# First chunk's score maxima taken by blocks of keys behind the feed-forward, with reordered helpers around them and a new prelude

## The chip, the core and the metric

The kernel runs on one NeuronCore of a Trainium2 chip. The engines named below are TensorE (PE, matmuls; PEld is its weight load), VectorE (DVE), ScalarE (ACT), GpSimd (POOL) and SyncE (SP, which here only issues DMAs). Each has its own instruction queue, worked through in order, and they meet at semaphores. The metric is the device time of one execution in microseconds; lower is better.

## What is computed

A small transformer block in float32 on x of 2048 tokens by 128 features, four residual parts one after the other:

```python
x = x + attn_a(layernorm(x))     # 16 heads; softmax over a D x D matrix of each head
x = x + ffn(layernorm(x))        # top-2 of 8 low-rank experts added to wi, relu, wo
x = x + attn_b(layernorm(x))     # 8 heads of 32, keys and values through a rank-64 latent,
                                 # softmax over all 2048 keys
x = x + ffn(layernorm(x))        # same weights again
```

`attn_a` folds into one 128x128 matrix: the heads' query-key products need only h^T h, so the kernel computes that Gram matrix, softmaxes it blockwise and multiplies h by the resulting `mix`. `attn_b` has true 2048x2048 scores for each of 8 heads. Their factors are large, so the kernel subtracts each query's maximum over all keys before exponentiating.

## The kernel before

**Tiling.** Tokens are in 4 blocks (`NB`) of 512, each of 4 tiles of 128. The work runs in stages.

**Prelude** (lines 887 to 924 of the PE program): layernorm 1 of four blocks on ACT and DVE; on PE, for each block, four transposes of h (L883) and four Gram products (L895); then the chain of small products that ends in `mix` (L900, L902, DVE L701 to L705 with an Exp on ACT, L915, L917). Between them PE builds the two experts' effective first weights (L907, L908; `wh`, `wl` are their high and low float16 halves) and the joined key and value weights `wkv` (L912). L923 multiplies h by `mix`, block by block.

**Feed-forward** (L997 to L1003): 16 items, four for a block. `hidden(i)` is six float16 matmuls (L939), ACT takes two relus (L467, L468), DVE combines them (L662), `down(i)` is four float32 matmuls (L949). Items i+2 of `hidden` stand ahead of item i of `down`. Finished blocks are worked on in the gaps: each instruction sequence has a `behind(i)`, and `slot(b, n) = 4(b+1)+n` says at which item step n of block b stands: add and statistics 0, variance 1, scale 2, transposes 3, keys projection 4 (L955), high and low halves 5. `high_half` (L461) and `low_half` (L656) are the float16 halves of the next feed-forward input.

**First stacks.** Scores are exact to float16 triples: rows of `Ks` and `Qs` hold high, low and high halves, stacked by DMAs of 32 rows a head. SP issues eight DMAs a block for high halves (L194), POOL four for low halves (L198). The blocks come in the order keys 0, queries 0, keys 1, 2, 3.

**Maxima of the first chunk** (L1047 to L1070). A chunk is 4 heads by 512 queries. PE computes 128x512 scores into pairs of PSUM banks 4..7 (L1026) and DVE takes their row maxima (L766, one instruction a pair); at most two pairs are in flight. `WIDE` = 38 pairs are done this way, 32 for chunk 0 and 6 for chunk 1. `part_of_maximum` orders them: for chunk 0, keys 0 and 1 for all 16 query tiles, then keys 2 and 3. Ahead of the first pair PE waits for the stacks of keys 0, queries 0 and keys 1. `beside(a)` are 19 further projections (11 float32 projections L955, 8 pairs of values L1042), one after some of the pairs 14 to 36; ACT copies them (L529, L532, L536), POOL subtracts (L405) and issues more stacks.

**Attention** (128 steps, 16 key tiles for each of 8 chunks): by step four scores (L1014, Qs against Ks), four Exps (L543), four weighted sums (L1102), and PE and DVE also compute the next chunks' maxima. Every four steps POOL adds four tiles of probabilities (L423, L427) over the first `GP = 512 - RAW` columns of each head, and PE sums the rest, `RAW` = 96 columns, from the tiles themselves (L1123) and the added part from `bsum` (L1119). In the last 16 steps DVE adds instead (`sum_block`, L804), PE projects the attention result of blocks 0 and 1 (L1140, `OUT_STEPS`), POOL normalises their tiles (L385) and PE transposes them (L883) in steps 117 and 118 (`TURN_STEPS`).

**Final feed-forward**: 16 items like the first, and four DMAs out.

Of the kernel before, what the change touches and what calls it, by code (L numbers as in the profile page):

```python
# [6 lines left out]
def build(nc, x_in, a_wqT, a_wkT, a_wv, a_woT, b_wqT, b_wd, b_wkT, b_wvT, b_woT,  # L7
# [4 lines left out]
    P = 128  # L12
    N, D = x_in.shape
    TT = N // P
    BK = 512
# [31 lines left out]
    with ctx:  # L47
# [70 lines left out]
        WKV = 2  # L118
# [44 lines left out]
        SLOTS = slot(NB - 1, HALVES) + 1  # L163

        def blocks_at(i, n):
            return [b for b in range(NB) if slot(b, n) == i]
# [11 lines left out]
        N_AUX, AUX_FROM = len(AUX) + KB // 2, 14  # L178
# [73 lines left out]
        RAW = 96  # L252
# [27 lines left out]
        OUT_STEPS, TURN_STEPS = (STEPS - 16, STEPS - 15, STEPS - 3), (STEPS - 11, STEPS - 10)  # L280
# [69 lines left out]
        def _(gp):  # L350
# [50 lines left out]
            low_rows(NB)  # L401
            for a, (g, n, b) in enumerate(AUX):
                cols = slice(b * BK, (b + 1) * BK)
# [33 lines left out]
        def _(act):  # L437
# [46 lines left out]
            for e in range(E2):  # L484
                act.wait_ge(s_weffp, e + 1)
                act.copy(wh[:, e, :], ps[:, 6 + e, :]).then_inc(s_wh, 1)
            act.wait_ge(s_wkvp, 1)
            act.copy(wkv, ps[:, WKV, :]).then_inc(s_wkv, 1)


            root(1, 1, 0, 1)
            normalise(1, 0, 1, range(2, TB))
            high_half(1, 0, TR)
            root(1, 2, 1, 2)
            normalise(1, 1, 2)
            act.wait_ge(s_sign, 1)
            relus(0)
            relus(1)
# [28 lines left out]
            for a, (g, n, b) in enumerate(AUX):  # L527
                act.wait_ge(s_aux, a + 1)
                act.copy(high[g][:, n, b * BK:(b + 1) * BK], ps[:, a % 4, :])  # L529
                if a >= 2:  # L530
                    act.wait_ge(s_lo1, a - 1)
                act.copy(full[:, a % 2, :], ps[:, a % 4, :]).then_inc(s_auxc, 1)  # L532
            for v in range(KB // 2):
                a = len(AUX) + v
                act.wait_ge(s_aux, a + 1)
# [682 lines left out]
```

## Time and profile before

| | us |
|---|---|
| median of 3 runs | 570.76 |
| lowest, highest | 569.8, 571.66 |
| the profiled execution's own time | 572.86 |
| its span, first to last instruction | 571.1 |

| engine | busy us | share |
|---|---|---|
| PE | 524.2 | 92% |
| DVE | 432.2 | 76% |
| POOL | 387.6 | 68% |
| ACT | 365.6 | 64% |

The span falls into the prelude (0 to 33 us), the first feed-forward (to 82), the maxima of the first chunk (to 141), attention (to 523) and the final feed-forward. The busy shares are means over these; each stage has to be read by its own waits.

### The profile page before, as it was taken

To read this page: it belongs to the slowest core of one execution; us is meant where nothing else is said; L and a number is where in the kernel's file an instruction comes from. 1 tells how busy PE (TensorE), PEld (TensorE's weight loads), DVE (VectorE), ACT (ScalarE), POOL (GpSimd) and SP (SyncE) were. 2 spreads that over 40 slices of the span, in tenths; PEclk is the share of its full clock that TensorE was granted. 3 is DMA by queue.
4 is the path that set the end of the run, shared out by engine and by line. 5 is a ranking of instruction groups with operands and counts; after the bars stand their busy time and mean duration, and the time that the engine had idled before them with its cause. 6 is when DMAs were issued, how large, how long until landed. Compare 5 with 4: busy or idle time off the path is not lost.

```text
span 571.1 us, 16104 instructions
## 1 busy us (share of the span) xinstructions
PE 524.2 (92%) x6776; PEld 269.5 (47%) x6776; DVE 432.2 (76%) x782; ACT 365.6 (64%) x700; POOL 387.6 (68%) x197
## 2 busy tenths in 40 slices
PE   3878966898999999999999999999999999799887
PEld 3645642244354554455455445445545535234565
DVE  5347447898988888887888878888888863888653
ACT  5454531255876777776777777777677777497353
POOL 4103252294799999999999999999999997600110
PEclk9979996799999999999999999999999999799999
DMA  6000031165000004002200400400130040030011
GB/s 186 2 0 2 9 75 29 28 170 135 2 4 2 3 3 21 6 3 9 16 4 3 23 3 3 22 4 3 8 18 4 2 22 3 4 18 1 2 38 37
DMA packets 20778, 13.23 MB, mean 23 GB/s; under 512 B 9986, under 2 KB 18434, under 8 KB 20706
## 3 DMA queue, kind: packets, MB, share of 16 engines
q1 hardware_dynamic: 17810, 8.53, 11.8%
q0 software_dynamic: 1504, 2.82, 1.9%
q8 instruction: 53, 0.87, 0.6%
q10 hardware_dynamic: 1392, 0.85, 0.5%
q14 instruction: 19, 0.16, 0.1%
HBM read 2.59 MB, written 1.05 MB: 6 GB/s over the span
## 4 chain that ended last, share of the span: by engine, by line
PE 64%; DVE 11%; POOL 8%; SPq 5%; ACT 5%; issue 3%; DMA 3%; ACTq 0%; DVEq 0%; POOLq 0%
PE ps L1014 28%; PE ps L1102 15%; DVE mpart L766 6%; PE ps L939 5%; PE ps L1119 4%; PE ps L1123 3%; SPq L194 3%; PE ps L949 3%; POOL bsum L427 3%; ACT prob L543 2%; POOL wide L385 2%; PE ps L883 1%; SPq L321 1%; PE ps L955 1%; POOL bsum L423 1%
## 5 line engine op out<-in xcount | busy, mean ns | idle before, releaser
L766 DVE TENSOR_REDUCE mpart<-ps 128x1 f32<-128x512 f32 (+1 forms) x474 | 315.1, 726 | 58.7 <-PE ps L1014 40.8
L543 ACT ACTIVATE prob<-ps 128x512 f32<-128x512 f32 x512 | 266.9, 610 | 58.7 <-PE ps L1014 57.7
L427 POOL TENSOR_TENSOR bsum<-bsum,prob 128x1664 f32<-128x1664 f32 x56 | 209.5, 3742 | 8.0
L1014 PE MATMUL ps<-Qs,Ks 98*32 98x512 f16 x2048 | 179.8, 380 | 2.1 <-DMA Qs<-ml 1.8
L1014 PE MATMUL ps<-Ks,Qs 96*32 96x512 f16 x1744 | 159.1, 380 | 0.7
L1102 PE MATMUL ps<-prob,V 128*32 128x512 f32 x1024 | 135.1, 596 | 0.3 <-ACT prob L543 0.3
L423 POOL TENSOR_TENSOR bsum<-prob 128x1664 f32<-128x1664 f32 x28 | 104.8, 3744 | 15.7 <-ACT prob L543 15.7
L385 POOL TENSOR_SCALAR wide<-x,rstd,shift 128x128 f32<-128x128 f32 x40 | 25.2, 642 | 103.9 <-DVE shift L641 103.9
L1014 PEld LDWEIGHTS ps<-Qs,Ks 98*32 98x32 f16 x2048 | 61.2, 96 | 66.5 <-ACT prob L543 35.0
L1014 PEld LDWEIGHTS ps<-Ks,Qs 96*32 96x32 f16 x1744 | 51.6, 95 | 71.4 <-DVE mpart L766 30.6
L1102 PEld LDWEIGHTS ps<-prob,V 128*32 128x32 f32 x1024 | 34.2, 111 | 24.7 <-issue 3.1
L939 PE MATMUL ps<-wide,wh 128*128 128x512 f16 x128 | 40.3, 398 | 3.2 <-DVE wide L656 3.1
L554 ACT COPY osum<-ps 128x512 f32<-128x512 f32 x28 | 16.4, 586 | 40.0 <-PE ps L1123 40.0
L467 ACT ACTIVATE prob<-ps,size 128x512 f32<-128x512 f32 x32 | 21.9, 686 | 30.9 <-PE ps L939 29.0
L949 PE MATMUL ps<-wo,prob 128*128 128x128 f32 x256 | 34.3, 278 | 4.8 <-DVE x L671 2.5
L949 PEld LDWEIGHTS ps<-wo,prob 128*128 128x128 f32 x256 | 32.6, 191 | 11.5 <-DVE prob L662 4.6
L662 DVE SCALAR_TENSOR_TENSOR prob<-prob,tv 128x512 f32<-128x512 f32 x32 | 23.8, 747 | 15.4 <-ACT prob L468 15.3
L1026 PE MATMUL ps<-Ks,Qs 96*128 96x512 f16 x76 | 26.2, 442 | 8.4 <-DVE mpart L766 5.2
L1119 PE MATMUL ps<-bsum,ones 128*32 128x416 f32 (+1 forms) x256 | 29.6, 532 | 0.0
L883 PE MATMUL ps<-ident,wide 128*128 128x128 f32 x64 | 11.9, 316 | 17.2 <-ACT wide L456 11.1
L1123 PEld LDWEIGHTS ps<-prob,ones 128*32 128x32 f32 x896 | 21.6, 110 | 11.9 <-issue 11.9
L939 PE MATMUL ps<-wide,wl 128*128 128x512 f16 x64 | 25.3, 395 | 0.0
(117 smaller groups left out, 376.8 us busy)
## 6 DMA issues: line engine op xcount, KB each, us to landing
rcol<-osum SPq DMA_DIRECT2D x112, 2.0 KB, 1.8
orec<-orow SPq DMA_DIRECT2D x28, 64.0 KB, 5.9
x<-x_in SPq DMA_DIRECT2D x4, 256.0 KB, 4.9
Ks<-prob SPq DMA_DIRECT2D x32, 32.0 KB, 1.9
out<-x SPq DMA_DIRECT2D x4, 256.0 KB, 2.3
Ks<-prob SPq DMA_DIRECT2D x6, 128.0 KB, 2.7
Ks<-prob POOLq DMA_DIRECT2D x6, 128.0 KB, 3.9
Qs<-prob SPq DMA_DIRECT2D x6, 128.0 KB, 2.8
```

Source lines behind the costliest of these rows:

```text
L385: gp.tensor_scalar(h[:, t, :], x[:, t, :], rstd[:, t:t + 1], shift[:, t:t + 1], ALU.mult, ALU.add).then_inc(s_nrv[k], 1)
L423: gp.tensor_tensor(total, gp_part(prob[:, s0, :]), gp_part(prob[:, s0 + 1, :]), ALU.add).then_inc(s_add, 1)
L427: gp.tensor_tensor(total, total, gp_part(prob[:, s0 + n, :]), ALU.add).then_inc(s_add, 1)
L543: act.activation(prob[:, step % NP, j * BK:(j + 1) * BK], ps[:, ring_of_score(e), :], ACT.Exp, scale=SCALE).then_inc(s_p, 1)
L766: dve.reduce_max(mpart[:, col, j:j + 1], src, axis=AX).then_inc(s_maxed, 1)
L939: last = mm(ps[:, hidden_bank(i) + e, :], w[:, e, ft * P:(ft + 1) * P], h16, start=(n == 0), stop=(n == 2))
L949: last = mm(ps[:, YB, t * P:(t + 1) * P], r[i // ITEMS][:, ft, t * P:(t + 1) * P], wo[:, ft, :], start=(ft == 0 and t == 0), stop=(ft == F ...
L1014: last = mm(ps[j * HD:(j + 1) * HD, bank, :], rows[:, j * HD:(j + 1) * HD], columns, start=True, stop=True)
L1026: last = mm(ps[:, bank, :], rows, columns, start=True, stop=True)
L1102: last = mm(ps[j * HD:(j + 1) * HD, OB, :], V[:, kb, hd * HD:(hd + 1) * HD], prob[:, step % NP, j * BK:(j + 1) * BK], start=(kb == 0), sto ...
L1119: last = mm(ps[j * HD:(j + 1) * HD, bank, 0:n], ones[:, :], bsum[:, u % 2, j * BK:j * BK + n], start=(in_ring or u % 4 == 0), stop=(in_rin ...
L1123: last = mm(ps[j * HD:(j + 1) * HD, bank, n:BK], ones[:, :], prob[:, (4 * u + k) % NP, j * BK + n:(j + 1) * BK], start=False, stop=(k == 3 ...
```

## The change

- **Prelude.** Before all else PE does 25 products of the identity with itself (`WARM`), whose result is not used. The second expert's effective weights and `wkv` move behind the sixteen products with `mix`; ACT's and DVE's copies of them move with them. `wkv` now shares bank 0 with the feed-forward output, so `down(0)` waits for its copy, and ACT takes it between the relus of items 0 and 1.
- **Feed-forward.** On ACT the high halves of blocks 2 and 3 and those of the first keys and queries stand ahead of the same item's relus. Block 2's third transposes and what follows them come one item later.
- **Maxima.** Chunk 0 goes key block by key block: 8 pairs against keys 0, 8 against keys 1, and so on, each group waiting for its own stack. One DVE instruction gives two maxima, one a bank. The 19 projections stand behind pairs 4 to 36, with other banks and waits; POOL puts the low rows of keys 3 behind three of its subtractions.
- **Attention.** `RAW` is 88, so POOL adds 424 columns a head. The transposes of blocks 0 and 1 for the final feed-forward stand in steps 119 and 121.

```diff
-        WKV = 2
+        WKV = YB
+        WARM = 25
...
+        BEHIND = (0, 0, 1, 0)
         def blocks_at(i, n):
-            return [b for b in range(NB) if slot(b, n) == i]
+            return [b for b in range(NB) if slot(b, n) + (BEHIND[b] if n >= TURNED else 0) == i]
...
-        N_AUX, AUX_FROM = len(AUX) + KB // 2, 14
+        N_AUX, AUX_FROM = len(AUX) + KB // 2, 4
+        def aux_bank(a):
+            return (YB, QB)[a % 2] if a < 4 else (TR, LB, YB, QB)[a % 4]
+        def aux_before(a):
+            return max([k + 1 for k in range(a) if aux_bank(k) == aux_bank(a)], default=0)
+        AUX_AHEAD = 3
...
             if c == 0:
-                return c, n // 2 % (PARTS // NB), n // (PARTS // 2) * 2 + n % 2
+                return c, n % (PARTS // NB), n // (PARTS // NB)
...
-        RAW = 96
+        RAW = 88
...
-        OUT_STEPS, TURN_STEPS = (STEPS - 16, STEPS - 15, STEPS - 3), (STEPS - 11, STEPS - 10)
+        OUT_STEPS, TURN_STEPS = (STEPS - 16, STEPS - 15, STEPS - 3), (STEPS - 9, STEPS - 7)
...
# ACT, first feed-forward
-            for i in range(SLOTS):
-                if i in (2, 3):
-                    root(1, i + 1, i, i + 1)
+            def behind(i):
                 for b in blocks_at(i, SCALED):
                     root(2, b + 1, b, b + 1)
-                if i + 2 < ITEMS:
-                    relus(i + 2)
-                if i in HALVED2:
+                if i in HALVED2[1:]:
                     b = HALVED2.index(i) + 1
                     high_half(1, b, TURN2[b])
-                for b in blocks_at(i, COPIED):
-                    take_hT(b)
                 for b in blocks_at(i, HALVES):
                     take_high(FIRST_KEYS[b])
                 if i == QUERY_HALVES:
                     take_high(FIRST_QUERIES)
+                if i + 2 < ITEMS:
+                    relus(i + 2)
...
+                for b in blocks_at(i, COPIED):
+                    take_hT(b)
...
# PE
+            pe.wait_ge(s_const, 1)
+            for _ in range(WARM):
+                mm(ps[:, 0, 0:P], ident[:, :], ident[:, :], start=True, stop=True)
...
+                if i == 0:
+                    pe.wait_ge(s_wkv, 1)
...
-            for m in range(3):
-                pe.wait_ge(s_stack[m], 16 * 8)
-                pe.wait_ge(s_lows[m], 16 * 4)
             for m in range(WIDE):
-                if m == PARTS // 4:
-                    for n in (3, 4):
-                        pe.wait_ge(s_stack[n], 16 * 8)
-                        pe.wait_ge(s_lows[n], 16 * 4)
+                c, col, j = part_of_maximum(first_part(m))
+                if m == 0:
+                    pe.wait_ge(s_stack[FIRST_QUERIES], 16 * 8)
+                    pe.wait_ge(s_lows[FIRST_QUERIES], 16 * 4)
+                if c == 0 and col == 0:
+                    pe.wait_ge(s_stack[FIRST_KEYS[j]], 16 * 8)
+                    pe.wait_ge(s_lows[FIRST_KEYS[j]], 16 * 4)
```

PE in the prelude, from the product that makes the softmax's argument to the first item of the feed-forward, before (L907 and L908 are the effective weights, L912 `wkv`, L923 the products with `mix`):

```order
L902 MATMUL ps<-prob 128x128
L907 MATMUL ps<-prob 128x512
L908 MATMUL ps<-prob,ident 128x512
L907 MATMUL ps<-prob 128x512
L908 MATMUL ps<-prob,ident 128x512
L912 MATMUL ps<-prob 128x256 x2
L915 MATMUL ps<-prob 128x128
L917 MATMUL ps<-prob 128x128
L923 MATMUL ps<-prob,wide 128x128 x16
L883 MATMUL ps<-ident,wide 128x128 x4
```

The same stretch of the changed program (L955 and L956 are the effective weights, L1032 `wkv`, L966 the products with `mix`):

```order
L949 MATMUL ps<-prob 128x128
L955 MATMUL ps<-prob 128x512
L956 MATMUL ps<-prob,ident 128x512
L960 MATMUL ps<-prob 128x128
L962 MATMUL ps<-prob 128x128
L966 MATMUL ps<-prob,wide 128x128 x16
L955 MATMUL ps<-prob 128x512
L956 MATMUL ps<-prob,ident 128x512
L925 MATMUL ps<-ident,wide 128x128 x4
L1032 MATMUL ps<-prob 128x256 x2
```

One pair of effective weights and `wkv` have moved from ahead of the last small products to behind the sixteen products with `mix`.

ACT in the feed-forward, items 4 to 6, before (L467 and L468 are relus, L461 is the high half of block 2, L450 a square root):

```order
L467 ACTIVATE prob<-ps,size 128x512
L468 ACTIVATE prob<-ps 128x512
L467 ACTIVATE prob<-ps,size 128x512
L468 ACTIVATE prob<-ps 128x512
L461 CAST wide<-ps 128x512
L450 ACTIVATE std<-std,eps 128x4
L467 ACTIVATE prob<-ps,size 128x512
```

And now (L485 and L486 relus, L479 the high half, L468 the root):

```order
L485 ACTIVATE prob<-ps,size 128x512
L486 ACTIVATE prob<-ps 128x512
L479 CAST wide<-ps 128x512
L485 ACTIVATE prob<-ps,size 128x512
L486 ACTIVATE prob<-ps 128x512
L468 ACTIVATE std<-std,eps 128x4
L485 ACTIVATE prob<-ps,size 128x512
```

The high half has moved ahead of one pair of relus.

PE from the end of the feed-forward into the maxima, before (L949 ends the feed-forward, L883 are transposes, L1026 the scores of pairs, two a pair, L955 projections):

```order
L949 MATMUL ps<-wo,prob 128x128 x12
L883 MATMUL ps<-ident,wide 128x128 x4
L1026 MATMUL ps<-Ks,Qs 128x512 x2
L955 MATMUL ps<-wide,prob 128x512
L1026 MATMUL ps<-Ks,Qs 128x512 x12
L883 MATMUL ps<-ident,wide 128x128 x4
L1026 MATMUL ps<-Ks,Qs 128x512 x4
L955 MATMUL ps<-wide,prob 128x512
L1026 MATMUL ps<-Ks,Qs 128x512 x12
L955 MATMUL ps<-wide,prob 128x512
```

And now (L995, L925, L1077 and L1001 in their places):

```order
L995 MATMUL ps<-wo,prob 128x128 x12
L1077 MATMUL ps<-Ks,Qs 128x512 x2
L925 MATMUL ps<-ident,wide 128x128 x4
L1077 MATMUL ps<-Ks,Qs 128x512 x4
L1001 MATMUL ps<-wide,prob 128x512
L1077 MATMUL ps<-Ks,Qs 128x512 x4
L1001 MATMUL ps<-wide,prob 128x512
L1077 MATMUL ps<-Ks,Qs 128x512 x2
L1001 MATMUL ps<-wide,prob 128x512
L1077 MATMUL ps<-Ks,Qs 128x512 x2
L925 MATMUL ps<-ident,wide 128x128 x4
L1077 MATMUL ps<-Ks,Qs 128x512 x2
```

The first pair has moved ahead of block 2's transposes, and projections stand between the early pairs, where twelve score products stood in a row.

## Rows read from the trace of the kernel before

**Rows 1.** The page's 40 slices: the PE clock granted, in tenths.

```profile
PEclk9979996799999999999999999999999999799999
```

**Rows 2.** Chain of waits, 0 to 160 us: start us, us, what.

```profile
10.70 1.71 PE ps L895 x8
...
15.46 0.89 PE ps L895 x8
...
22.07 0.86 PE ps L908 x2
22.93 1.06 PE ps L912 x4
...
25.66 1.17 PE ps L923 x8
...
33.11 6.87 PE ps L939 x18
```

**Rows 3.** Timeline, prelude: start us, us, engine, instruction, [idle before <- releaser].

```profile
11.67 1.65 ACT L456 ACTIVATE wide<-x,shift,rstd 128x128 f32<-128x128 f32 x4 [0.47 <-DVE shift L641]
```

**Rows 4.** Timeline, first feed-forward and its end.

```profile
39.81 1.05 PE L949 MATMUL ps<-wo,prob 128*128 128x128 f32 x8
...
41.96 0.69 DVE L656 TENSOR_TENSOR wide<-ps,wide 128x512 f16<-128x512 f32 x1 [1.57 <-ACT wide L461]
...
55.84 0.60 PE L939 MATMUL ps<-wide,wh 128*128 128x512 f16 x2 [1.58 <-DVE wide L656]
...
63.08 1.13 PE L949 MATMUL ps<-wo,prob 128*128 128x128 f32 x8 [0.53 <-DVE x L671]
...
80.39 1.16 PE L949 MATMUL ps<-wo,prob 128*128 128x128 f32 x8 [1.34 <-DVE prob L662]
...
81.59 0.69 DVE L671 TENSOR_TENSOR x<-ps,x 128x512 f32<-128x512 f32 x1 [0.97 <-PE ps L949]
```

**Rows 5.** Timeline, stacks and maxima (SPq: DMA issues of SyncE).

```profile
73.15 6.23 SPq L194 DMA_DIRECT2D Qs<-prob  x8
...
86.11 0.59 PE L1026 MATMUL ps<-Ks,Qs 96*128 96x512 f16 x2 [2.94 <-DMA Ks<-prob]
...
86.81 1.23 DVE L766 TENSOR_REDUCE mpart<-ps 128x1 f32<-128x1024 f32 x1 [4.53 <-PE ps L1026]
...
141.18 4.05 ACT L543 ACTIVATE prob<-ps 128x512 f32<-128x512 f32 x7 [0.37 <-PE ps L1014]
```

**Rows 6.** Waits of DVE, 86.8 to 132.79 us: us in total, times, longest.

```profile
DVE mpart L766 <- PE ps L1026: 9.8, 6, 4.5
```

**Rows 7.** Windows: stretch, us, busy (instructions) of PE, PEld, DVE, ACT, POOL; clock, DMA share, GB/s.

```profile
86.80:132.79 45.99, 38.54 (x113) 15.49 (x112) 40.19 (x45) 16.01 (x30) 25.38 (x37) 0.82 0.32 84
```

**Rows 8.** Chain of waits, maxima.

```profile
97.25 1.12 PE ps L883 x4
...
100.07 1.71 PE ps L955 x2
```

**Rows 9.** Groups by form, 150 to 530 us.

```profile
L427 POOL TENSOR_TENSOR bsum<-bsum,prob 128x1664 f32<-128x1664 f32 x56 | 209.5, 3742 | 8.0
```

**Rows 10.** Waits of POOL, 145 to 455 us: us in total, times, longest.

```profile
POOL bsum L423 <- ACT prob L543: 15.4, 11, 10.9
```

**Rows 11.** Chain of waits, attention: one quad's totals on PE.

```profile
184.77 0.70 PE ps L1119 x8
185.47 0.66 PE ps L1123 x32
```

**Rows 12.** Timeline, end of attention.

```profile
487.02 9.47 POOL L385 TENSOR_SCALAR wide<-x,rstd,shift 128x128 f32<-128x128 f32 x8 [5.49 <-DVE shift L641]
...
489.22 4.81 DVE L804 TENSOR_TENSOR bsum<-bsum,prob 128x2048 f32<-128x2048 f32 x2
...
494.83 1.11 PE L883 MATMUL ps<-ident,wide 128*128 128x128 f32 x4 [4.09 <-POOL wide L385]
...
500.33 8.40 ACT L543 ACTIVATE prob<-ps 128x512 f32<-128x512 f32 x16 [2.62 <-PE ps L1014]
```

More of the change, by code:

```diff
@@ L483, in _, with effective @@
             act.preload_act_table(ACT.Sqrt)
-            for e in range(E2):
+            def effective(e):
                 act.wait_ge(s_weffp, e + 1)
                 act.copy(wh[:, e, :], ps[:, 6 + e, :]).then_inc(s_wh, 1)
+            effective(0)
+            root(1, 1, 0, 1)
+            normalise(1, 0, 1, range(2, TB))
+            effective(1)
+            high_half(1, 0, TR)
+            root(1, 2, 1, 2)
+            act.wait_ge(s_sign, 1)
+            relus(0)
+            normalise(1, 1, 2)
             act.wait_ge(s_wkvp, 1)
             act.copy(wkv, ps[:, WKV, :]).then_inc(s_wkv, 1)
[L491 to L497, printed above, removed]
             relus(1)
@@ L524, in _, with take_beside @@
                     take_high(FIRST_QUERIES)
-            for a, (g, n, b) in enumerate(AUX):
-                act.wait_ge(s_aux, a + 1)
[L529 to L535, printed above, removed]
-                act.copy(V[:, 2 * v:2 * v + 2, :].rearrange("p a b -> p (a b)"), ps[:, a % 4, :]).then_inc(s_auxc, 1)
+                if i + 2 < ITEMS:
+                    relus(i + 2)
+                if i == HALVED2[0]:
+                    high_half(1, 1, TURN2[1])
+                for b in blocks_at(i, COPIED):
+                    take_hT(b)
+            for i in range(ITEMS):
+                if i in (2, 3):
+                    root(1, i + 1, i, i + 1)
+                behind(i)
+            def take_beside(a):
+                act.wait_ge(s_aux, a + 1)
+                bank = ps[:, aux_bank(a), :]
+                if a < len(AUX):
+                    g, n, b = AUX[a]
+                    act.copy(high[g][:, n, b * BK:(b + 1) * BK], bank)
+                    if a >= 2:
+                        act.wait_ge(s_lo1, a - 1)
+                    act.copy(full[:, a % 2, :], bank).then_inc(s_auxc, 1)
+                else:
+                    v = 2 * (a - len(AUX))
+                    act.copy(V[:, v:v + 2, :].rearrange("p a b -> p (a b)"), bank).then_inc(s_auxc, 1)
+            for m in range(WIDE):
+                if m % 2 == 0 and ITEMS + m // 2 < SLOTS:
+                    behind(ITEMS + m // 2)
+                if aux_after(m) is not None:
+                    take_beside(aux_after(m))
             act.preload_act_table(ACT.Exp)
@@ L717, in _ @@
             add_first(1)
+            effective_low(1)
             low_half(1, 0, TR)
@@ L904, in _, with effective @@
             pe.wait_ge(s_hT0, NB)
-            for e in range(E2):
+            def effective(e):
                 pe.wait_ge(s_pick, e + 1)
@@ L908, in _ @@
                 mm(ps[:, 6 + e, :], ident[:, :], wi, start=False, stop=True).then_inc(s_weffp, 1)
-            pe.wait_ge(s_wb, 16 * 5)
-            for n, w in enumerate((bwk, bwv)):
-                last = mm(ps[:, WKV, n * H * HD:(n + 1) * H * HD], bwd, w, start=True, stop=True)
-            last.then_inc(s_wkvp, 1)
+            effective(0)
             pe.wait_ge(s_az, 3)
@@ L924, in _ @@
                 last.then_inc(s_mixp, 1)
+            effective(1)
             def hidden(i):
@@ L979, in turn_third @@
                 transposes(2, b, TR)
-            pe.wait_ge(s_wl, E2)
             pe.wait_ge(s_x1, 1)
             turn_second(0)
+            pe.wait_ge(s_wb, 16 * 5)
+            for n, w in enumerate((bwk, bwv)):
+                last = mm(ps[:, WKV, n * H * HD:(n + 1) * H * HD], bwd, w, start=True, stop=True)
+            last.then_inc(s_wkvp, 1)
+            pe.wait_ge(s_wl, E2)
             pe.wait_ge(s_x1, 2)
```

46 lines of the change are left out of this document (26 added, 20 removed).

## The prediction

> **What bounds the kernel now.** I read the slices first, then the chain of waits up to the first Exp, then the timeline of each place where the chain changes engines. The slices show the PE clock below full speed in five of forty slices [rows 1]: one in the first feed-forward, three around 86 to 114 us, one at the end of attention. The reader should see that these are just the places that the change touches. Up to the first Exp at 141.18 us [rows 5] no engine is full: the chain runs through the prelude's small products, the feed-forward, a stack of DMAs that PE waits for at 86.11, and then DVE's maxima. In attention PE has no time to spare and POOL little. At the end of attention PE stands 4.09 us for POOL's normalised tiles [rows 12].
>
> **Prelude.** The Gram products of block 0 and 1 take 1.71 us for eight records, those of block 2 and 3 take 0.89 [rows 2]: PE ran at 1.2 GHz until about 15 us and at 2.4 after. A 128-wide product is thus 0.427 us at the low level and 0.222 at the high one. The 25 new products start when the identity is there (about 1.5 us) and take 10.7 us if all run low. The engine rose 5.4 us after its first work; with the same lag here 12.6 are done low, 12.4 high (2.8 us), and they end near 9.7, where real work begins (9.6). The Gram chain is then held by its last tiles, which ACT ends at 11.67 + 1.65 = 13.32 [rows 3]: two blocks of transposes (0.44) and products (0.89) from 13.35 end at 16.05 instead of 17.7, so **1.65 us** earlier.
>
> Between L902 and L915 stand two effective weights and wkv, 3.44 + 1.06 us. The last effective weight product is 0.86 and wkv 1.06 [rows 2]. Now one pair, 1.72 us, stands there and the softmax chain beside it takes just as long. So L915 goes from 23.92 to 19.6, and the products with mix start at 21.3, not at 25.66 [rows 2]: **4.35 us** earlier. They run 3.85 us, until 25.15; the second effective weight fills 25.15 to 26.9, the transposes follow 0.25 later than the normalised tiles would allow, and DVE's two extra low halves come ahead of the low half that starts the feed-forward. That one starts at 29.25 instead of 33.11: 3.85 left. PE no longer stands idle ahead of it, so I expect the high clock; 18 products that took 6.87 us [rows 2] take 18 x 0.216 = 3.9. ACT now sets down(0): relus of item 0 from 30.6 to 31.8, four tiles to 33.4, wkv's copy to 34.0. down(0) goes from 39.81 to 34.0, 5.8 us. But DVE was the late one just behind (L656 at 41.96 [rows 4] follows ACT's relus and high half, which are 4.95 us earlier), and what follows hangs on it. **Term A: 4.95 us.**
>
> **Feed-forward.** PE waits 1.58 us for block 2's low half, 0.53 for an add that stands behind block 3's, 1.34 for the last combine, which stands behind a low half of keys 1 [rows 4]. In each case the high half's input was ready before the relus that stood ahead of it, since PE does those transposes or that projection before the item's hidden products. With the high half ahead it fills time in which ACT waited. The first two waits go, the third falls to some 0.2. **Term B: 3.2 us.** No relu is delayed, for the same reason. The shift of block 2's transposes costs nothing here: they were PE's only stall between feed-forward and stack.
>
> **Start of the maxima.** DVE ends the feed-forward at 81.59 + 0.69 = 82.28 and starts the maxima at 86.81, since PE waits for keys 1, third in SP's queue [rows 4, 5]. Now keys 0 and queries 0 suffice. SP's eight query DMAs ended at 73.15 + 6.23 = 79.38 [rows 5]; their high half is 2.3 us earlier for its new place and all is 7 us earlier, so they land near 71, ahead of the feed-forward's new end at 73.4. **Term C: 4.5 us.** DVE's first maximum is then at 74.1 (86.81 - 12.7). Keys 1 have to land by pair 8 (about 84; I work out 77), keys 2 by pair 16 (94; 86), keys 3 by pair 24 (105; 95, behind three subtractions and six DMAs on POOL). None is late.
>
> **Length of the maxima.** From 86.80 to 132.79 are 45.99 us [rows 7], of which DVE waited 9.8 - 4.5 = 5.3 for PE [rows 6]. The floor is 40.7. Two outputs an instruction instead of one should cost nothing; I bound it by 0 and 0.05 us each, up to 1.6 in all. The projections now stand from pair 4 on, and a pair's share of PE falls from 1.2 us to 0.43 + 0.86 / 1.8 = 0.91 at the high clock. Waits that stay: about 0.3 each at six projections (for the third block's transposes, for low halves), and one stretch at the low level. There a pair takes 0.87 and a projection 1.71, transposes 1.12 [rows 8], 1.8 us a pair against DVE's 1.2. Between pairs 5 and 7 PE still waits for POOL's tiles as it does before, and in such lulls the granted clock fell, so I count 2 us for it. Waits of 4.0 in place of 5.3: **Term D: 1.3 us** (2.5 more if the clock holds, 3 less if it falls twice more).
>
> The Trainium skill, page TensorE: Matmul & The Clock Gate, section A second HAM failure mode: psum-queue depth-cycling, says that a PE that pauses briefly and often between groups while it cycles through PSUM banks can swing between the two clock levels. The mean clock of 0.82 in these 46 us [rows 7] agrees. By that rule the early pairs swing as they did before, and term D is nothing or below.
>
> **Attention.** RAW 88 adds 32 of 1664 elements to 84 POOL additions of 3742 ns [rows 9]: 0.072 us each, 6.0 in all. POOL waited 15.4 - 10.9 = 4.5 us for ACT in 300 us [rows 10], so it is nearly full but has no more than 1.5 us to gain on PE, and its result is used some 3 to 4 us after it is ready. PE saves 8 of 96 columns of 0.66 us and adds 8 of 416 of 0.70 [rows 11]: 0.042 us for each of 28 quads. **Term E: 1.2 us**; bounds +1.2 and, if POOL's deficit of 1.5 reaches PE, -0.3.
>
> **End of attention.** Transposes at step 117 wait until 494.83; the second part of step 118 gives its first Exp at 500.33 [rows 12]. Moved to steps 119 and 121, they let PE go on at 490.8, but total(28), in step 118, needs DVE's third sum, which ends at 489.22 + 4.81 = 494.03 [rows 12]. So the wait doesn't vanish, it changes hands: PE stands for DVE until 494.1, then 0.86 for the totals, and that Exp comes at 495.3. **Term F: 5.0 us.** From there ACT is the bound (2.1 us a step), and the two sets of transposes hide. The next things late are block 1's four tiles on POOL (about 500 against 500.7 for step 121) and DVE's sum for total(29) (502.9 against 502.6). Bounds: 5.3, or 1.3 if one of them holds PE.
>
> POOL's eight tiles take 9.47 us [rows 12], 1.2 each, where they take 0.43 alone. The Trainium skill, page SBUF — State Buffer, section Who interferes with whom, says that a DVE instruction with two SBUF inputs blocks a GpSimd one that reads SBUF. The trace agrees: one tile goes through between each two of DVE's sums. By it block 1's tiles must slip between two more sums, which is how I get 500.
>
> **Sum.** 4.95 + 3.2 + 4.5 + 1.3 + 1.2 + 5.0 = 20.15. Span 571.1 - 20.15 = 550.95; the profiled execution took 572.86 for its 571.1, so 552.7; it is 2.1 above the median of the runs, so 550.6 us on their scale.
>
> **Rivals.**
> (1) The clock. PE falls to the low level again and again in the maxima. For: it did so three times before, and the early pairs still leave PE lulls. Against: projections now fill just these pairs, and the feed-forward leads in without the 2.94 us wait. Three more stretches as short as those between 86 and 114 us, each losing about 1.4: 4.2 us, **554.8**.
> (2) The end of attention only moves its wait. For: both margins are under 1 us. Against: DVE's three sums of 2.3 us fit into the 8.4 us that ACT needs for four steps. Term F 1.3: **554.3**.
> (3) The new products run too long. If the clock rises only behind them, they end at 12.2, and four blocks at 1.33 end at 17.5, not 16.05: 1.5 us later, **552.1**. For: the rise is not in the trace. Against: PE rose after 5.4 us of work.
> (4) POOL becomes attention's bound: term E -0.3, **552.1**.
> (5) Slower than before. The clock stays at 1.2 GHz from the end of the feed-forward on. PE's work in the 38 pairs is then 38 x 0.87 + 19 x 1.71 + 2 x 1.71 + 2 x 1.12 = 71.2 us; from 73.4 this ends at 144.6, with the table load and first scores an Exp at about 145.5, 4.3 later than before instead of 14 earlier. With E and F that is 569.1; each further us low in attention costs 0.5, and beyond 7 us there it is slower by more than 0.3%. At 16 us: **573**. For it: only that PE, behind its work at the low level, wouldn't be let up. Against: at 111 us PE was continuously busy and got its clock back.
>
> **Numbers.** Forecast 0.50, (1) 0.20, (2) 0.12, (3) 0.07, (4) 0.07, (5) 0.04. For 8 in 10 the range takes in (1) to (4), above them the bound of the two-output maxima and some of both (1) and (2), and below the forecast a clock that holds (2.5) and sums that start sooner: 546.5 to 557. Within 0.3% is what a measurement of this kernel can't tell from no change. Faster 0.95, same 0.02, slower 0.03.
>
> **What would show it.** Products with mix at 21.3; L939's first 18 at 0.22 each; down(0) at 34; no idle over 0.3 us ahead of the matmuls that answer to 55.84, 63.08 and 80.39; first maximum at 74 and 32 maxima within 45 us; first Exp near 127; PE waiting for DVE, not POOL, in step 118. I am wrong if the clock row shows more low slices than one up to 115 us, if POOL never waits for ACT in attention, or if PE waits for POOL ahead of the moved transposes.

## The result, and the profile after

The changed kernel takes 550.72 us, the median of 4 runs from 550.07 to 552.58, against 571.21 in 4 runs of the kernel before: a ratio of 0.965, with a 95% interval of 0.961 to 0.968. The profiled run took 550.56 us with a span of 548.7, so the span lost 22.4 us where the prediction had 20.15.

The page of the changed kernel, its slices; they answer to [rows 1]:

```profile
span 548.7 us, 16204 instructions
...
PEclk9999999999999999999999999999999999999999
```

No slice is below full speed; the low ones of the kernel before are gone. There were four, not five as the prediction says, and two of them, not three, lie between 86 and 114 us; windows of 2 us there do show three low stretches (86 to 90, 92 to 104 and 108 to 112 us).

Timeline of PE and DVE in the changed kernel, prelude to the first maximum (start us, us, engine, line, out<-in, count, in brackets the idle time before and what ended it). L931 are the 25 products of the identity, two records each, L942 Gram products, L966 products with `mix`, L983 `hidden`, L995 `down`, L692 a low half, L707 the feed-forward's last add; compare [rows 2, 4, 5]:

```profile
1.52 7.72 PE L931 MATMUL ps<-ident 128*128 128x128 f32 x50 [1.52 <-POOL ident L369]
...
10.42 1.06 PE L942 MATMUL ps<-wide 128*128 128x128 f32 x8
...
21.90 3.84 PE L966 MATMUL ps<-prob,wide 128*128 128x128 f32 x32 [0.38 <-DVE prob L744]
...
29.66 0.59 PE L983 MATMUL ps<-wide,wh 128*128 128x512 f16 x2 [0.70 <-DVE wide L692]
...
34.52 1.13 PE L995 MATMUL ps<-wo,prob 128*128 128x128 f32 x8 [0.54 <-ACT prob L519]
...
37.02 0.69 DVE L692 TENSOR_TENSOR wide<-ps,wide 128x512 f16<-128x512 f32 x1 [0.79 <-ACT wide L479]
...
71.86 1.16 PE L995 MATMUL ps<-wo,prob 128*128 128x128 f32 x8 [0.27 <-DVE prob L698]
...
72.86 0.60 PE L1077 MATMUL ps<-Ks,Qs 96*128 96x512 f16 x2
73.06 0.69 DVE L707 TENSOR_TENSOR x<-ps,x 128x512 f32<-128x512 f32 x1 [0.97 <-PE ps L995]
73.78 1.23 DVE L807 TENSOR_REDUCE mpart<-ps 128x2 f32<-128x1024 f32 x1
```

The fourth line from the end is the last combine's wait, 0.27 us where it was 1.34. The last two stand 0.03 us apart: DVE goes from the feed-forward into the maxima without the 4.53 us idle of [rows 5].

Windows, the 32 maxima of the changed kernel (columns as in [rows 7]), and DVE's waits in them:

```profile
73.78:115.03 41.25, 34.02 (x121) 15.09 (x122) 39.66 (x45) 17.46 (x32) 29.65 (x46) 1.00 0.55 130
```

```profile
DVE mpart L807 <- PE ps L1077: 1.3, 3, 0.6
```

41.25 us instead of 45.99, clock 1.00 instead of 0.82, waits of 1.3 us instead of 5.3.

Attention. POOL's waits for ACT, then its sums by form:

```profile
POOL bsum L441 <- ACT prob L579: 19.0, 2, 18.4
```

```profile
L445 POOL TENSOR_TENSOR bsum<-bsum,prob 128x1696 f32<-128x1696 f32 x56 | 213.1, 3806 | 8.0
```

18.4 of the 19.0 us is the wait for the first tiles of all. Behind it POOL waits once, for 0.6 us: it is full.

Timeline, end of attention of the changed kernel, compare [rows 12] (L846 DVE's sums, L1175 totals, L925 transposes, L579 Exps, L858 the attention adds of blocks 1 and 2):

```profile
462.75 0.69 DVE L858 TENSOR_TENSOR x<-ps,x 128x512 f32<-128x512 f32 x1 [2.22 <-PE ps L1196]
...
467.86 15.79 POOL L401 TENSOR_SCALAR wide<-x,rstd,shift 128x128 f32<-128x128 f32 x8 [4.19 <-DVE shift L677]
...
470.06 4.81 DVE L846 TENSOR_TENSOR bsum<-bsum,prob 128x2048 f32<-128x2048 f32 x2
...
474.98 1.07 PE L1175 MATMUL ps<-bsum,ones 128*32 128x512 f32 x8 [1.91 <-issue]
...
476.30 7.21 ACT L579 ACTIVATE prob<-ps 128x512 f32<-128x512 f32 x14 [2.59 <-PE ps L1065]
...
478.13 0.66 PE L925 MATMUL ps<-ident,wide 128*128 128x128 f32 x4
...
483.71 0.66 PE L925 MATMUL ps<-ident,wide 128*128 128x128 f32 x4 [1.36 <-POOL wide L401]
...
494.69 0.69 DVE L858 TENSOR_TENSOR x<-ps,x 128x512 f32<-128x512 f32 x1 [0.97 <-PE ps L1196]
```

PE's wait in step 118 is 1.91 us and ends as DVE's third sum does (470.06 + 4.81 = 474.87; the row says issue). Then a wait that was not in the forecast: 1.36 us for POOL's last normalised tile. Eight tiles now take 15.79 us instead of 9.47.

That is not one pace of 1.97 us a tile instead of 1.2. POOL's tiles by shorter windows, first in the kernel before:

```profile
489.42 7.07 POOL L385 TENSOR_SCALAR wide<-x,rstd,shift 128x128 f32<-128x128 f32 x7
491.88 4.61 POOL L385 TENSOR_SCALAR wide<-x,rstd,shift 128x128 f32<-128x128 f32 x6
```

and in the changed kernel:

```profile
467.86 7.34 POOL L401 TENSOR_SCALAR wide<-x,rstd,shift 128x128 f32<-128x128 f32 x3 [4.19 <-DVE shift L677]
481.05 2.60 POOL L401 TENSOR_SCALAR wide<-x,rstd,shift 128x128 f32<-128x128 f32 x1
```

A tile takes 0.44 us or 2.4 to 2.6 us, and nothing between. The long ones run beside one of DVE's two-input sums each. Before, three sums met tiles (three tiles in 487.02 to 494.34, then five in 2.15 us). Now six sums do, since PE's wait no longer keeps DVE from going on to the next ones: six long tiles and two short.

The gain by stage, each the difference of one event's time in the two traces:

| stretch | before, us | after, us | gain | term |
|---|---|---|---|---|
| start to item 0's low half | 41.96 | 37.02 | 4.94 | A 4.95 |
| to the feed-forward's last add | 39.63 | 36.04 | 3.59 | B 3.2 |
| to the first maximum | 5.22 | 0.72 | 4.50 | C 4.5 |
| 32 maxima | 45.98 | 41.25 | 4.73 | D 1.3 |
| to attention's second group of scores | 8.19 | 8.22 | -0.03 | none |
| to block 1's add | 340.93 | 339.50 | 1.43 | E 1.2 |
| to block 2's add | 35.10 | 31.94 | 3.16 | F 5.0 |
| to the end | 54.09 | 54.01 | 0.08 | none |
| span | 571.1 | 548.7 | 22.4 | 20.15 |

### The profile page after: what moved, and what is told of

It reads as the page before. It is cut to its first block, busy times and chain, and to the rows that moved or that the text cites. A ratio compares the mean times of both kernels' runs of the same rounds, so it can differ in the third digit from the quotient of the medians.

```text
span 548.7 us, 16204 instructions
## 1 busy us (share of the span) xinstructions
PE 517.3 (94%) x6826; PEld 269.1 (49%) x6826; DVE 431.9 (79%) x782; ACT 365.4 (67%) x700; POOL 398.9 (73%) x197
## 4 chain that ended last, share of the span: by engine, by line
PE 51%; POOL 20%; DVE 15%; ACT 4%; issue 3%; SPq 2%; DMA 2%; ACTq 0%; POOLq 0%; DVEq 0%
PE ps L1065 21%; PE ps L1158 11%; POOL bsum L445 11%; POOL bsum L441 6%; DVE mpart L807 5%; PE ps L983 5%; DVE mpart L809 4%; PE ps L995 4%; POOL wide L401 3%; PE ps L1175 3%; PE ps L1179 2%; ACT prob L579 1%; SPq L337 1%; PE ps L1001 1%; ACT prob L485 1%
## 5 line engine op out<-in xcount | busy, mean ns | idle before, releaser
L809 DVE TENSOR_REDUCE mpart<-ps 128x1 f32<-128x512 f32 (+1 forms) x442 | 277.5, 690 | 47.2 <-PE ps L1065 39.5
L579 ACT ACTIVATE prob<-ps 128x512 f32<-128x512 f32 x512 | 266.6, 610 | 55.6 <-PE ps L1065 54.7
L445 POOL TENSOR_TENSOR bsum<-bsum,prob 128x1696 f32<-128x1696 f32 x56 | 213.1, 3806 | 8.0
L441 POOL TENSOR_TENSOR bsum<-prob 128x1696 f32<-128x1696 f32 x28 | 106.7, 3811 | 19.0 <-ACT prob L579 19.0
L401 POOL TENSOR_SCALAR wide<-x,rstd,shift 128x128 f32<-128x128 f32 x40 | 31.5, 800 | 83.0 <-DVE shift L677 83.0
L983 PE MATMUL ps<-wide,wh 128*128 128x512 f16 x128 | 38.1, 379 | 0.9 <-DVE wide L692 0.7
L485 ACT ACTIVATE prob<-ps,size 128x512 f32<-128x512 f32 x32 | 22.0, 686 | 25.0 <-PE ps L983 23.1
L807 DVE TENSOR_REDUCE mpart<-ps 128x2 f32<-128x1024 f32 x32 | 37.2, 1218 | 1.5 <-PE ps L1077 1.3
L995 PE MATMUL ps<-wo,prob 128*128 128x128 f32 x256 | 34.3, 278 | 4.0 <-DVE x L707 1.8
L995 PEld LDWEIGHTS ps<-wo,prob 128*128 128x128 f32 x256 | 32.6, 191 | 10.8 <-issue 3.9
L1175 PE MATMUL ps<-bsum,ones 128*32 128x424 f32 (+1 forms) x256 | 29.4, 528 | 1.9 <-issue 1.9
L1077 PE MATMUL ps<-Ks,Qs 96*128 96x512 f16 x76 | 22.8, 381 | 4.9 <-DVE mpart L807 4.1
L1179 PEld LDWEIGHTS ps<-prob,ones 128*32 128x32 f32 x896 | 20.4, 110 | 12.3 <-issue 12.3
L983 PE MATMUL ps<-wide,wl 128*128 128x512 f16 x64 | 24.3, 379 | 0.0
```

The lines of the kernel that those rows point to most:

```text
L401: gp.tensor_scalar(h[:, t, :], x[:, t, :], rstd[:, t:t + 1], shift[:, t:t + 1], ALU.mult, ALU.add).then_inc(s_nrv[k], 1)
L441: gp.tensor_tensor(total, gp_part(prob[:, s0, :]), gp_part(prob[:, s0 + 1, :]), ALU.add).then_inc(s_add, 1)
L445: gp.tensor_tensor(total, total, gp_part(prob[:, s0 + n, :]), ALU.add).then_inc(s_add, 1)
L579: act.activation(prob[:, step % NP, j * BK:(j + 1) * BK], ps[:, ring_of_score(e), :], ACT.Exp, scale=SCALE).then_inc(s_p, 1)
L807: dve.reduce_max(mpart[:, col:col + 2, j], src, axis=AX).then_inc(s_maxed, 1)
L809: dve.reduce_max(mpart[:, col, j:j + 1], src.rearrange("p a b -> p (a b)"), axis=AX).then_inc(s_maxed, 1)
```

## The experiments

Not turned back alone were the place of keys 3's low rows on POOL and the banks and waits of the projections. The kernel before was run beside them again, with medians of 571.9 us (first eight kernels) or 570.57 (the last three). Spans are of profiled runs. "After" is the changed kernel; the diffs are against it.

### Turn steps back to 117 and 118

```diff
-        OUT_STEPS, TURN_STEPS = (STEPS - 16, STEPS - 15, STEPS - 3), (STEPS - 9, STEPS - 7)
+        OUT_STEPS, TURN_STEPS = (STEPS - 16, STEPS - 15, STEPS - 3), (STEPS - 11, STEPS - 10)
```

> The changed kernel with the transposes of blocks 0 and 1 back in steps 117 and 118; all else as changed. Theory (the wait only changes hands, and a second wait of 1.4 us before block 1's transposes took some of the gain): the changed kernel's span of 548.7 us grows by the 3.2 us that the trace shows, to about 552, with one PE wait of about 4 us for POOL and a lower granted clock behind it. Rival (the full 5.0 us of my term): 553.7. Rival (the transposes' place is worth little, and the late part is shorter for what came before it): under 550.

Measured: 554.52 us, ratio 0.969 (0.964 to 0.974); span 551.7, 3.0 above after's. Timeline of this kernel, PE and POOL:

```profile
468.35 9.51 POOL L401 TENSOR_SCALAR wide<-x,rstd,shift 128x128 f32<-128x128 f32 x8 [3.96 <-DVE shift L677]
...
476.18 1.04 PE L925 MATMUL ps<-ident,wide 128*128 128x128 f32 x4 [4.15 <-POOL wide L401]
```

The wait for POOL is back, 4.15 us as in [rows 12], POOL's eight tiles take 9.51 us again, and from block 1's add to block 2's it takes 34.44 us against 31.94: 2.5 us of the 3.0. Behind the wait the granted clock fell to 0.57 in 476 to 480 us, and the four transposes took 1.04 us instead of 0.66. The rest is mostly a second fall, at 118 to 122 us, far from the edit (see the last section). So the moved transposes are worth 2.5 to 3.2 us, not 5.0.

### 96 raw columns, and 80

```diff
-        RAW = 88
+        RAW = 96
```

> The changed kernel with POOL adding 416 columns a head again (RAW 96). Theory (term of RAW: PE has 0.042 us less to do in each of 28 quads): the attention part is 1.2 us longer, span 549.9, and POOL waits again some 4 us for ACT in the middle of attention. Rival (POOL is what bounds attention in the changed kernel): the span stays or falls below 548.7.

```diff
-        RAW = 88
+        RAW = 80
```

> The changed kernel with RAW 80: POOL adds 432 columns a head, 0.07 us more an addition, 6 us in all, PE again 1.2 us less. Theory (POOL has no idle time left at RAW 88: after its first addition it waited 0.6 us in 340): POOL's lag grows by about 5 us, uses up the 2 us that its result is early, and attention gets 3 to 4 us longer; span 551 to 553. Rival (POOL still isn't late for anybody): span 547.5.

Measured: 96 gave 552.15 us, 0.964 (0.960 to 0.969), span 550.9; 80 gave 554.82, 0.971 (0.968 to 0.974), span 552.6. From attention's second group of scores to block 1's add: 340.78 us with 96, 339.50 with 88, 342.23 with 80. POOL's waits, first with 96, then with 80:

```profile
POOL bsum L441 <- ACT prob L579: 23.2, 9, 19.5
```

```profile
POOL bsum L441 <- ACT prob L579: 18.4, 1, 18.4
```

With 96 it waits 3.7 us behind its first wait, with 88 0.6, with 80 never. The ten kernels here with 88 columns take 339.2 to 339.8 us for this stretch, so both differences stand clear of it. The eight columns between 96 and 88 give 1.28 us, as PE's saving of 1.2 says; the next eight cost 2.73, since POOL's sums of 3884 ns then set the pace: PE's weight loads for the totals wait 13.2 us for POOL, and with 88 columns not at all. The setting stands just where POOL fills up. With 80, PE's wait in step 118 also grew, from 1.91 to 3.02 us, and the clock fell behind it: another 1.5 us between the two adds.

### Projections from pair 14, without and with filling products

```diff
-        N_AUX, AUX_FROM = len(AUX) + KB // 2, 4
+        N_AUX, AUX_FROM = len(AUX) + KB // 2, 14
```

> The changed kernel with the 19 projections behind pairs 14 to 36 again instead of 4 to 36. Theory (spreading them keeps PE busy enough for the high clock and PE ahead of DVE): the granted clock falls between 77 and 92 us, and the 32 maxima take 43 to 46 us instead of 41.25; span 550.5 to 553.5. Rival (the clock holds because the feed-forward leads in without a pause, not for the projections): the maxima stay within 42.3 us, and the span within 549.8; what it then loses is only PE's tighter pairs from 14 on.

The second has this too, with three products of the identity behind each of pairs 1 to 13 that nobody reads:

```diff
+                if m == 1:
+                    pe.wait_ge(s_xf, NB)
+                if 1 <= m < AUX_FROM:
+                    for _ in range(3):
+                        mm(ps[:, YB, 0:P], ident[:, :], ident[:, :], start=True, stop=True)
```

> The kernel with projections behind pairs 14 to 36 once more, but PE does three products of the identity (0.66 us at the high clock, result unused) behind each of pairs 1 to 13. Theory (what the spread gave was the clock): the granted clock stays high, and the 32 maxima take 42 to 44 us instead of 46.8, although PE does more; span 550.5 to 552. Rival (the late projections themselves cost it, by their waits for copies and PE's full pairs): the maxima stay near 46 us or get longer for the extra work.

Measured: 556.34 us, 0.971 (0.967 to 0.975), span 554.6, without them; 554.4, 0.971 (0.968 to 0.974), span 552.0, with them. Windows from the first maximum to the last, and between; first without:

```profile
81.00:99.00 18.00, 14.13 (x35) 5.19 (x36) 14.97 (x15) 3.32 (x6) 4.94 (x10) 0.72 0.14 35
...
73.77:120.57 46.80, 37.18 (x117) 15.88 (x118) 40.10 (x46) 16.49 (x31) 27.59 (x42) 0.89 0.34 87
```

and with the filling products:

```profile
81.00:99.00 18.00, 16.28 (x89) 10.89 (x88) 16.34 (x16) 5.03 (x10) 6.79 (x11) 1.00 0.14 36
...
73.52:118.52 45.00, 40.22 (x195) 24.85 (x196) 39.83 (x46) 16.48 (x31) 27.51 (x42) 1.00 0.35 92
```

Without projections in the early pairs the clock is 0.72 from 81 to 99 us, and the maxima take 5.55 us more than after's 41.25. Filling PE's gaps brings the clock back to 1.00, and 1.8 of the 5.55. The other 3.75 stay. DVE waits 4.8 us in all for PE there: 1.5 at 84 to 88 us, where after's own 1.3 lie too (84 to 92 us), and 3.2 in the late pairs, where it doesn't wait at all in after. Both theories hold in part: spreading pays by PE's free time in the early pairs, and, for a third of it, by the clock. A miss in size: 46.8 was above the 43 to 46 given, and 45.0 above 42 to 44.

### Old order of the first chunk's pairs

```diff
-                return c, n % (PARTS // NB), n // (PARTS // NB)
+                return c, n // 2 % (PARTS // NB), n // (PARTS // 2) * 2 + n % 2
...
-                if m == 0:
-                    pe.wait_ge(s_stack[FIRST_QUERIES], 16 * 8)
-                    pe.wait_ge(s_lows[FIRST_QUERIES], 16 * 4)
-                if c == 0 and col == 0:
-                    pe.wait_ge(s_stack[FIRST_KEYS[j]], 16 * 8)
-                    pe.wait_ge(s_lows[FIRST_KEYS[j]], 16 * 4)
+                for n in {0: (0, 1, 2), PARTS // 4: (3, 4)}.get(m, ()):
+                    pe.wait_ge(s_stack[n], 16 * 8)
+                    pe.wait_ge(s_lows[n], 16 * 4)
```

One maximum an instruction again, as before.

> The changed kernel with the old order of chunk 0's maxima, keys 0 and 1 together and then 2 and 3, with the waits for keys 1 ahead of the first pair. Theory (the gain of the new order is the wait for keys 1's stack): keys 1 is issued until 74.4 and lands near 76.3, the first maximum starts at 77 instead of 73.8, span 551.9. Rival (with an earlier and faster feed-forward the wait is nearly gone anyway): below 550. Beyond the wait: a pause of 3 us there may bring the low clock back, which would add 1 to 3 us to the maxima.

Measured: 555.28 us, 0.972 (0.969 to 0.975), span 555.2 where 551.9 was expected, 6.5 above after. Timeline:

```profile
76.93 1.01 PE L1076 MATMUL ps<-Ks,Qs 96*128 96x512 f16 x2 [4.22 <-DMA Ks<-prob]
```

```profile
78.05 1.22 DVE L806 TENSOR_REDUCE mpart<-ps 128x1 f32<-128x1024 f32 x1 [4.61 <-PE ps L1076]
```

The first maximum comes 4.27 us later. It starts 5.31 us after the feed-forward's last add (72.74 us) where after has 0.72: 4.59 us, which is term C. Behind the wait PE runs at its low level (the two matmuls take 1.01 us, in after 0.60), the mean clock of the maxima is 0.92, and they take 43.12 us: 1.9 more. Another 0.7 us comes at the end of attention, where PE's wait in step 118 is 2.31 us instead of 1.91 and the clock falls behind it. One-output reductions take 1.22 us like the two-output ones, so the second output is free.

### Relus first again

```diff
-                if i in HALVED2[1:]:
+                if i + 2 < ITEMS:
+                    relus(i + 2)
+                if i in HALVED2:
...
-                if i + 2 < ITEMS:
-                    relus(i + 2)
```

> The changed kernel with ACT's relus ahead of the high halves again, in the feed-forward alone. Theory (three waits of PE, 3.2 us by the trace of before, come from that order): PE idles about 1.6, 0.5 and 1.3 us again, the end of the feed-forward goes from 73.1 to 76.3 us, and the first maximum and the span with it: 551.9. Rival (the stacks' DMAs land late enough to swallow part of it): the span grows by less than 2.

Measured: 553.89 us, 0.969 (0.966 to 0.972), span 552.4. The feed-forward's last add starts at 76.55 us instead of 73.06. PE's waits of [rows 4] are back at once:

```profile
50.80 0.60 PE L981 MATMUL ps<-wide,wh 128*128 128x512 f16 x2 [1.58 <-DVE wide L690]
...
58.05 1.13 PE L993 MATMUL ps<-wo,prob 128*128 128x128 f32 x8 [0.53 <-DVE x L705]
```

3.5 us for 3.2 expected: term B is the order on ACT. From item 0's low half (36.92) to that add it takes 39.63 us, to the hundredth what it took in the kernel before, although block 2's transposes still stand one item later here. So their shift costs and gives nothing.

### No products at the start

```diff
-            for _ in range(WARM):
-                mm(ps[:, 0, 0:P], ident[:, :], ident[:, :], start=True, stop=True)
```

> The changed kernel without the 25 products of the identity at the start. Theory (they bring PE to 2.4 GHz before its first real work): the first copy behind the Gram products starts at 18.1 instead of 16.63, the clock is high from about 15 us on as in the kernel before, and the span is 1.5 us longer, 550.2. Rival (they also carry the clock into the feed-forward): the 18 first hidden products run at 0.38 us apart and the span grows by 3 or more.

Measured: 552.28 us, 0.964 (0.960 to 0.968), span 549.7, 1.0 above after where 1.5 was expected. The first Gram products take 1.91 us and run low until about 14.5:

```profile
10.32 1.91 PE L940 MATMUL ps<-wide 128*128 128x128 f32 x8
```

The first maximum starts 0.74 us later. (Nine kernels with the same instructions up to the feed-forward's last add start it at 72.64 to 73.06 us, after being the last of them; here it starts at 73.79, so against the earliest it is 1.15 us.) The clock's later course is the same in the profiled executions, so the rival, that these products carry the clock into the feed-forward, falls.

### Old order of the prelude, with the products at the start kept

```diff
+            effective(1)
+            pe.wait_ge(s_wb, 16 * 5)
+            for n, w in enumerate((bwk, bwv)):
+                last = mm(ps[:, WKV, n * H * HD:(n + 1) * H * HD], bwd, w, start=True, stop=True)
+            last.then_inc(s_wkvp, 1)
```

This stands ahead of the last two small products again, gone from its new place, and with it ACT's and DVE's copies; `wkv` is in bank 2 again.

> The changed kernel with the old order of the prelude: both effective weights and wkv ahead of the last small products, their copies with them; the 25 products at the start stay. Theory (the order takes 1.72 + 1.06 us out of the chain to mix, and keeps PE busy ahead of the feed-forward so that it starts at the high clock): the products with mix start at about 24.6 instead of 21.9, PE stands idle some 3 us ahead of the feed-forward, its first 18 hidden products run at the low clock (6.9 us instead of 3.9), and the low half that I call the late one (at 37.0) comes near 40.9; span 552.5. Rival (the clock at the feed-forward's start costs nothing behind it, since ACT sets the pace there): only the 2.8 us less what was given back, span about 550.5.

Measured: 553.84 us, 0.970 (0.967 to 0.973), span 551.0. Timeline:

```profile
24.24 3.84 PE L973 MATMUL ps<-prob,wide 128*128 128x128 f32 x32 [0.38 <-DVE prob L744]
29.58 0.63 PE L925 MATMUL ps<-ident,wide 128*128 128x128 f32 x4 [1.50 <-ACT wide L474]
31.70 0.59 PE L989 MATMUL ps<-wide,wh 128*128 128x512 f16 x2 [1.49 <-DVE wide L692]
```

The products with `mix` start 2.3 us later, the first maximum 2.2 (75.99). PE stands idle for 1.5 us twice ahead of the feed-forward, as long as in the kernel before, and yet its clock doesn't fall, as it did there in [rows 1]. So in this execution my theory, that filling this gap is what keeps the clock up, does not hold.

The other three executions leave it open. They took 553.65 to 555.08 us at mean granted clocks of 0.991 to 0.994; the changed kernel's four took 550.07 to 552.58 at 0.994 to 1.000. A stretch at the low level like that of [rows 2], 6.87 us, takes some 0.006 off a mean (an estimate: half of 6.87 over 551), and no trace shows where these executions lost theirs.

### Turn steps 119 and 122

```diff
-        OUT_STEPS, TURN_STEPS = (STEPS - 16, STEPS - 15, STEPS - 3), (STEPS - 9, STEPS - 7)
+        OUT_STEPS, TURN_STEPS = (STEPS - 16, STEPS - 15, STEPS - 3), (STEPS - 9, STEPS - 6)
```

> The changed kernel with block 1's transposes one step later, in step 122. Theory (the 1.36 us that PE waits for POOL's last tile before them is lost time, since ACT runs dry behind it): 1 us shorter, span 547.7. Rival (DVE's third sum for the next total is the next late thing): no change, since PE then waits for DVE at the total in step 122.

Measured: 551.13 us, 0.965 (0.962 to 0.967), span 549.2, 0.5 above after instead of 1.0 below. Timeline of PE and POOL:

```profile
489.72 3.22 POOL L434 TENSOR_TENSOR wide<-wide,orec 128x512 f32<-128x512 f32 x1 [6.01 <-DMA orec<-orow]
```

```profile
485.12 0.66 PE L925 MATMUL ps<-ident,wide 128*128 128x128 f32 x4
...
493.09 2.02 PE L1196 MATMUL ps<-bwo,wide 128*128 128x128 f32 x16 [1.83 <-POOL wide L434]
```

The wait of 1.36 us is gone, but one of 1.83 has come, for POOL's division L434, which took 3.22 us beside DVE's sums. Neither theory had named it.

### Block 1's tiles on DVE

```diff
-                normalise(3, range(b * TB, (b + 1) * TB), max(b, 1))
+                if b != 1:
+                    normalise(3, range(b * TB, (b + 1) * TB), max(b, 1))
...
+                if step == STEPS - 10:
+                    dve.wait_ge(s_ln[3], 1)
+                    for t in range(TB, 2 * TB):
+                        dve.tensor_scalar(h[:, t, :], x[:, t, :], rstd[:, t:t + 1], shift[:, t:t + 1],
+                                          ALU.mult, ALU.add).then_inc(s_nrm[3], 1)
...
+                if b == 1:
+                    pe.wait_ge(s_nrm[3], TB)
```

> The changed kernel with block 1's four tiles for the last feed-forward normalised by DVE in step 118, ahead of a sum, instead of by POOL. Theory (POOL's tiles are held up by DVE's two-input sums, 2 us a tile, and this made PE wait 1.36 us ahead of block 1's transposes): that wait goes, DVE pays 1.2 us for four tiles, and the second part of step 122 comes 0.5 to 1 us earlier; span 548. Rival (DVE is itself the late engine in these steps): no gain or a loss of up to 1.2.

Measured: 549.55 us, 0.962 (0.960 to 0.965), span 547.6. Timeline of DVE, then PE (L931 are the transposes):

```profile
475.10 1.07 DVE L879 TENSOR_SCALAR wide<-x,rstd,shift 128x128 f32<-128x128 f32 x4
```

```profile
482.14 0.66 PE L931 MATMUL ps<-ident,wide 128*128 128x128 f32 x4
...
484.40 1.07 PE L1181 MATMUL ps<-bsum,ones 128*32 128x512 f32 x8 [0.20 <-issue]
```

Four tiles take DVE 1.07 us where four cost POOL 7.88. PE no longer waits ahead of the transposes, and from block 1's add to block 2's it takes 30.96 us instead of 31.94. This is the fastest version of all. It beats the kernel before beyond doubt; against the changed kernel it is 1.1 us of span and 1.2 of the medians, within the intervals' overlap.

## Why the prediction held, and where it did not

The forecast of 550.6 us and the 550.72 measured agree better than the steps do, and by luck. Term D was 3.4 us too small, F 1.8 too large, B and E 0.4 and 0.2 too small: the span lost 2.25 us more than the sum says. That did not show in the time, since the forecast also took off 2.1 us because the profiled execution of before lay above its median. That of the changed kernel lies 0.16 below its own. Two misses of like size cancelled.

- **A, prelude: held in its sum, less so in its parts.** 4.94 us for 4.95, and the step named was the one that counted: ACT's relu and high half led DVE. On the way there the products with `mix` came at 21.90, not 21.3: the last Gram products ended about 0.5 us later than worked out; this was absorbed further on. The products at the start, worked out at 1.65 us, are worth 0.7 to 1.2 when left out, and the order 2.2 where 2.70 was worked out. The old prelude order ran at the high clock, so it also shows that part: from the first hidden product to item 0's low half it takes 7.53 us, before 8.85, after 7.36. The high clock in item 0 gives some 1.3 us. Its reason, that PE no longer stands idle ahead of the feed-forward, is not shown: the clock held with the old order and with no products at the start, and of the profiled executions only that of the kernel before, which has neither the new order nor the products, fell there.
- **B, feed-forward: held.** 3.59 for 3.2, and 3.59 from the same event when only the order on ACT is turned back.
- **C, start of the maxima: held.** 4.50, and 4.59 when only the order of the pairs is turned back.
- **D, length of the maxima: the term that was mis-sized,** 4.73 us where it had 1.3. The step that failed reads "one stretch at the low level", for which 2 us were counted. There was none in the profiled execution. (The six waits of 0.3 and these 2 us add up to 3.8, not to the 4.0 that stand there.) It named what a held clock would add (2.5, so 3.8); the waits counted beside it, some 2 us at six projections, came to 1.3. That makes waits of 1.3 us where 4.0 were forecast; DVE's own work is another 0.5 us shorter (39.66 against 40.19). With all this the first Exp came at 123.09, not near 127. Rival 1, a clock that falls more often, is not what after did; the kernel with late projections did fall, to 0.72 in 18 us.
- **E, attention: held.** 1.43 for 1.2, 1.28 when turned back alone, with some 0.3 us between kernels of one setting. POOL was near its end as said; rival 4 did not come at 88 columns, and came at 80.
- **F, end of attention: mis-sized,** 3.16 where it had 5.0. PE did change from waiting for POOL to waiting for DVE, and the Exp of step 118 came 4.87 us earlier within this stretch (24.03 in all, 19.16 of them from before it). But block 1's four tiles were not there "about 500" (481 in this kernel's time): they ended at 483.65. The prediction had them slip between two more of DVE's sums; they met three. The third started at 481.13, beside the last tile, which then took 2.60 us instead of 0.44. Its 1.2 us a tile was no pace but a mean, of three tiles of 2.4 to 2.5 us and five of 0.44. The sign named for being wrong, PE waiting for POOL ahead of the moved transposes, is there. That is rival 2, in size between it and the forecast. Its repair on DVE gave back 1.0 us, and the later turn step moved the wait to POOL's division.

The rule cited for term D (the Trainium skill, page TensorE: Matmul & The Clock Gate, section A second HAM failure mode: psum-queue depth-cycling) would have the clock swing where PE pauses often. In the changed kernel it stayed at 1.00, although PE waited eleven times for DVE in these pairs, 4.1 us in all. With projections only from pair 14 on it did fall, and products that fill the gaps stopped that. The trace agrees for early pairs without projections, and not for those with them.

The rule cited for POOL's tiles (the Trainium skill, page SBUF — State Buffer, section Who interferes with whom) agrees: a tile takes 2.4 to 2.6 us beside a two-input sum and 0.44 alone, and a division up to 3.22 beside the sums, where seven of the changed kernel take 1.31 us in the mean.

## What to carry to other kernels

When one wait is taken from the end of a chain, work out again everything that ran in that wait's shadow: each of POOL's tiles can wait out a whole sum of DVE's, and the removed wait had kept three of these sums away from them. Don't take a mean over a group for a pace before you have seen single instructions. Independent work on PE belongs in the stretch where another engine sets the pace, spread from its first instruction: in this kernel that was free there, took load from the crowded end, and went with a clock that held. Ahead of a group of relus, ask which of ACT's inputs is there first; the order of a queue was worth 3.5 us without a single instruction saved.

## What the runs showed that I had not expected

- **A fall of the clock that comes and goes.** In two kernels whose instructions up to there are those of the changed kernel (96 raw columns, turn steps 117 and 118) PE fell to 1.2 GHz in 118 to 122 us, just where it has short waits for DVE before attention starts. Windows, with 96 raw columns, then the changed kernel:

```profile
118.00:122.00 4.00, 4.00 (x12) 2.49 (x11) 2.70 (x3) 0.59 (x1) 0.00 (x0) 0.57 0.01 2
```

```profile
118.00:122.00 4.00, 3.74 (x20) 2.04 (x18) 3.72 (x5) 1.37 (x3) 0.00 (x0) 1.00 0.01 2
```

  It cost 1.2 us: from the first maximum to attention's second group of scores these two take 50.6 and 50.7 us, the changed kernel and six others with the same maxima 49.5. What decides it was not found. The same must happen between executions of one kernel: the changed kernel's own four have mean granted clocks of 0.994 to 1.000, and the slowest of them, 552.58 us, is the one at 0.994. A difference of 1 us between two single profiles can be this, so the gains above were read between two events.
- **A pause alone did not tell where the clock falls.** It held through two pauses of 1.5 us in the old prelude order, and fell behind the same two in the kernel before. In step 118 it held through 1.91 us and fell behind 2.31, 3.02 and 4.15; at the start of the maxima it fell behind 4.22. But it also fell, at 118 us, behind two of 0.8.
- **One POOL tile for one sum of DVE's.** 0.44 us a tile alone, 2.4 to 2.6 beside a sum, whose pace is 2.4. How many sums meet the tiles decides what they cost.
- **A reduction with two outputs costs no more than with one:** 1218 ns in the mean of 32, 1.22 us for the single.
